# A decoder's last masked attention and its quantised layer as one phase

### Which function is being tuned?

```python
def _L1_xattn_ref(query, key, value, attention_mask):
    scores = jnp.einsum('bqd,bkd->bqk', query, key) * scale
    scores = jnp.where(causal[None, :, :], neg_inf, scores)
    scores = jnp.where(key_pad, neg_inf, scores)
    attn = jax.nn.softmax(scores, axis=-1)
    return jnp.einsum('bqk,bkd->bqd', attn, value)

def _L1_ffn_ref(x, clip_x, clip_down, w_gate, w_up, w_down):
    def _act_fake_quant(x, clip_factor):
        scale = jax.nn.sigmoid(clip_factor) * jnp.max(jnp.abs(x)) / QMAX
        return jnp.clip(_ste_round(x / scale), -QMAX - 1.0, QMAX) * scale
    def _weight_fake_quant(w):
        scale = jnp.max(jnp.abs(w), axis=1, keepdims=True) / QMAX
        return jnp.clip(_ste_round(w / scale), -QMAX - 1.0, QMAX) * scale
    xq = _act_fake_quant(x, clip_x[0])
    gate = jnp.einsum('bsh,ih->bsi', xq, _weight_fake_quant(w_gate))
    up = jnp.einsum('bsh,ih->bsi', xq, _weight_fake_quant(w_up))
    h = _act_fake_quant(jax.nn.silu(gate) * up, clip_down[0])
    return jnp.einsum('bsi,hi->bsh', h, _weight_fake_quant(w_down))

x = x + _L1_xattn_ref(_layernorm(x), ctx_1024, ctx_1024, mask_BxS2_ik1)
x = x + _L1_ffn_ref(_layernorm(x), ...)      # I = 352 hidden units
```

### Which lines change?

The two phases become one, `tail_phase`, with every loop unrolled. Statistics are taken by block, for the masked attention (s = 0) three blocks ahead, for the quantised layer (s = 1) one block behind, right after a block's residual. ScalarE normalises in place of VectorE, with -mean*rstd as bias. GpSimd takes the powers by block, the multiplication of the exponentials by 1/sum, the quantising of the weights, of x from the second block on, a third of h, and the last addition; ScalarE takes another third of h. SyncE loads the first context block, then the weights, then the rest of the context, into four buffers. PV and the bf16 transposes have two PSUM banks; gate, up and down share banks with the attention. The weights are transposed within the fourth block. In the diff removed lines are left out (they are in the functions above).

```diff
+        ctxT = sb("ctxT", [P, AHEAD, TOK])
+        ctxK = sb("ctxK", [T, AHEAD, BB, C])
...
+        xT_ps = ps("xT", [P, 512])
+        S_ps = [ps(f"S{i}", [P, 512]) for i in range(2)]
+        ET_ps = ps("ET", [P, 512])
+        PV_ps = [ps(f"PV{i}", [P, 512]) for i in range(2)]
+        T_ps = [ps(f"T{i}", [P, 1024], BF16) for i in range(2)]
+        G_ps = S_ps
+        U_ps = [ET_ps, PV_ps[0]]
+        D_ps = [xT_ps, PV_ps[1]]
...
+            def power(s, nb):
+                pool.wait_ge(var_ready[s], nb + 1)
+                if nb >= 1:
+                    pool.wait_ge(xn_ready if s == 0 else XN_ready, nb)
+                nc.gpsimd.tensor_tensor(rstd[s][:], var_eps[s][:], minus_half[:], ALU.pow).then_inc(rstd_ready[s], 1)
+            def normalise_e(nb):
+                pool.wait_ge(rsum_ready, nb + 1)
+                e = E[:, nb % 2]
+                nc.gpsimd.tensor_tensor(e, e, rsum[:, nb % 2, :].unsqueeze(2).broadcast_to([P, UB, T]), ALU.mult)\
+                    .then_inc(en_ready, 1)
...
+            def quantise_x(blk):
+                if blk >= 2:
+                    pool.wait_ge(xq_ready, blk - 1)
+                t = tx[:, blk % 2, :]
+                nc.gpsimd.tensor_scalar(t, XN[:, units(blk), :].rearrange("p u c -> p (u c)"), inv[:, 0:1], MAGIC,
+                                        ALU.mult, ALU.add).then_inc(tx_steps, 1)
+                pool.wait_ge(tx_steps, blk * 2 - 1)
+                nc.gpsimd.tensor_scalar(t, t, MAGIC - QMAX - 1.0, MAGIC + QMAX, ALU.max, ALU.min).then_inc(tx_steps, 1)
+            def quantise_h(blk):
+                if blk >= 2:
+                    pool.wait_ge(hq_ready, blk - 1)
+                nc.gpsimd.tensor_scalar(th[:, blk % 2, TOK:2 * TOK], HT[:, 1, blk * TOK:(blk + 1) * TOK], inv[:, 1:2], MAGIC,
+                                        ALU.mult, ALU.add).then_inc(th_ready[1], 1)
+            def add_residual(blk):
+                pool.wait_ge(y_scaled, blk + 1)
+                y3 = y[:, blk % 2, :].rearrange("p (u c) -> p u c", c=C)
+                nc.gpsimd.tensor_tensor(y3, y3, k.X[:, units(blk), :], ALU.add).then_inc(y_ready, 1)
...
+            power(0, 0)
+            power(0, 1)
+            quantise_rows(0)
+            power(0, 2)
+            quantise_rows(1)
+            normalise_e(0)
+            for blk in range(NB):
+                if blk + 3 < NB:
+                    power(0, blk + 3)
+                if blk + 1 < NB:
+                    normalise_e(blk + 1)
+                if blk >= 1:
+                    power(1, blk - 1)
+                if blk == 1:
+                    quantise_down()
+            power(1, NB - 1)
+            whole(0)
+            pool.wait_ge(scale_steps, 2)
+            for blk in range(1, NB):
+                quantise_x(blk)
+            whole(1)
+            pool.wait_ge(scale_steps, 4)
+            quantise_h(0)
+            quantise_h(1)
+            for blk in range(NB):
+                if blk + 2 < NB:
+                    quantise_h(blk + 2)
+                add_residual(blk)
...
+            transpose_x(0)
+            transpose_x(1)
+            pe.wait_ge(pad_ready, 1)
+            scores(0)
+            for blk in range(NB):
+                if blk + 1 < NB:
+                    scores(blk + 1)
+                transpose_e(blk)
+                if blk + 2 < NB:
+                    transpose_x(blk + 2)
+                weigh_values(blk)
+                if blk == 3:
+                    transpose_weights()
+            pe.wait_ge(wt_ready, 2)
+            turn_xq(0)
...
+            def normalise(s, nb):
+                act.wait_ge(centre_ready[s], nb + 1)
+                if s == 0 and nb >= 2:
+                    act.wait_ge(xnT_ps, nb - 1)
+                for u in range(UB):
+                    dst = XN[:, nb * UB + u, :] if s else xn[:, nb % 2, u, :]
+                    last = nc.scalar.activation(dst, k.X[:, nb * UB + u, :], ACT.Identity, bias=centre[s][:, u:u + 1],
+                                                scale=rstd[s][:, u:u + 1])
+                last.then_inc(XN_ready if s else xn_ready, 1)
...
+            def quantise_h(blk):
+                if blk >= 2:
+                    act.wait_ge(hq_ready, blk - 1)
+                nc.scalar.activation(th[:, blk % 2, 0:TOK], HT[:, 0, blk * TOK:(blk + 1) * TOK], ACT.Copy, bias=MAGIC,
+                                     scale=inv[:, 1:2]).then_inc(th_ready[0], 1)
+            def take_magic_h(blk):
+                act.wait_ge(clipped, blk + 1)
+                if blk >= 2:
+                    act.wait_ge(d_ps, blk - 1)
+                nc.scalar.activation(hq[:, blk % 2, :], th[:, blk % 2, :], ACT.Copy, bias=-MAGIC).then_inc(hq_ready, 1)
...
+            normalise(0, 0)
+            evacuate_xT(0)
+            normalise(0, 1)
+            evacuate_xT(1)
+            exponentials(0)
+            normalise(0, 2)
+            for blk in range(NB):
+                evacuate_e(blk)
+                if blk + 1 < NB:
+                    exponentials(blk + 1)
+                if blk + 2 < NB:
+                    evacuate_xT(blk + 2)
+                if blk >= 2:
+                    normalise(1, blk - 2)
+                if blk + 3 < NB:
+                    normalise(0, blk + 3)
+                if blk == 0:
+                    act.wait_ge(w_in, 16 * N_WEIGHTS)
+                    nc.scalar.activation(sig[:], clip[:], ACT.Exp, scale=-1.0).then_inc(sig_exp, 1)
+                if blk == 4:
+                    evacuate_weights()
+            normalise(1, NB - 2)
+            normalise(1, NB - 1)
+            take_magic_x(0)
             act.wait_ge(gu_ready, 1)
...
+            def statistics(s, nb):
+                if s:
+                    dve.wait_ge(x_done, nb + 1)
                 for u in range(UB):
+                    last = nc.vector.bn_stats(stats[s][:, u, :], k.X[:, nb * UB + u, :])
+                last.then_inc(stats_done[s], 1)
+                dve.wait_ge(stats_done[s], nb * 2 + 1)
+                for u in range(UB):
+                    last = nc.vector.bn_aggr(mv[s][:, u, :], stats[s][:, u, :])
+                last.then_inc(stats_done[s], 1)
+                dve.wait_ge(stats_done[s], nb * 2 + 2)
+                nc.vector.tensor_scalar(var_eps[s][:], mv[s][:, :, 1], EPS, None, ALU.add).then_inc(var_ready[s], 1)
+            def centres(s, nb):
+                dve.wait_ge(rstd_ready[s], nb + 1)
+                if nb >= 1:
+                    dve.wait_ge(XN_ready if s else xn_ready, nb)
+                nc.vector.scalar_tensor_tensor(out=centre[s][:], in0=mv[s][:, :, 0], scalar=-1.0, in1=rstd[s][:],
+                                               op0=ALU.mult, op1=ALU.mult).then_inc(centre_ready[s], 1)
...
+            def sums(nb):
+                p = nb % 2
+                dve.wait_ge(e_ready, nb + 1)
+                nc.vector.tensor_reduce(row_sum[:], E[:, p], AX.X, ALU.add).then_inc(sum_done, 1)
+                if nb >= 2:
+                    dve.wait_ge(en_ready, nb - 1)
+                dve.wait_ge(sum_done, nb + 1)
+                nc.vector.reciprocal(rsum[:, p, :], row_sum[:]).then_inc(rsum_ready, 1)
...
+            def quantise_h(blk):
+                if blk >= 2:
+                    dve.wait_ge(hq_ready, blk - 1)
+                nc.vector.tensor_scalar(th[0:LAST, blk % 2, 2 * TOK:3 * TOK], HT[0:LAST, 2, blk * TOK:(blk + 1) * TOK], inv[0:LAST, 1:2], MAGIC,
+                                        ALU.mult, ALU.add).then_inc(th_ready[2], 1)
+            def clip_h(blk):
+                for c in range(NC):
+                    dve.wait_ge(th_ready[c], blk + 1)
+                t = th[:, blk % 2, :]
+                nc.vector.tensor_scalar(t, t, MAGIC - QMAX - 1.0, MAGIC + QMAX, ALU.max, ALU.min).then_inc(clipped, 1)
...
+            statistics(0, 0)
+            dve.wait_ge(mask_in, 16)
+            nc.vector.tensor_scalar(pad[:], mask[:], 0.0, NEG, ALU.is_equal, ALU.mult).then_inc(pad_ready, 1)
+            centres(0, 0)
+            statistics(0, 1)
+            centres(0, 1)
+            weight_scales()
+            statistics(0, 2)
+            centres(0, 2)
+            subtract_max(0)
+            sums(0)
+            for blk in range(NB):
+                if blk + 1 < NB:
+                    subtract_max(blk + 1)
+                if blk >= 2:
+                    centres(1, blk - 2)
+                if blk + 3 < NB:
+                    statistics(0, blk + 3)
+                if blk >= 1:
+                    add_residual(blk - 1)
+                if blk + 1 < NB:
+                    sums(blk + 1)
+                if blk >= 3:
+                    magnitude_x(blk - 3)
+                if blk + 3 < NB:
+                    centres(0, blk + 3)
+                if blk >= 1:
+                    statistics(1, blk - 1)
+                if blk == 3:
+                    sigmoids()
+            centres(1, NB - 2)
+            add_residual(NB - 1)
+            statistics(1, NB - 1)
```

(227 more changed lines are left out.)

529 lines of the change are left out of this document (126 added, 403 removed).

### What does the profiler show before the change?

How to read it: one execution, slowest core, us unless ns; L and a number is a source line. 1 busy time by engine, 2 the same in 40 slices (tenths; PEclk the granted TensorE clock), 3 DMA queues, 4 the chain that set the end, 5 groups by cost and what they waited for, 6 DMA issues and landing times. The chain is left out here.

```text
span 1295.5 us, 39531 instructions
## 1 busy us (share of the span) xinstructions
PE 1035.7 (80%) x14827; PEld 838.1 (65%) x14828; DVE 892.4 (69%) x2134; ACT 548.0 (42%) x877; POOL 549.5 (42%) x686
## 2 busy tenths in 40 slices
PE   2999968999935779999975999999999994661453
PEld 1566654666634679999974888888888884441112
DVE  1778764878643934444426999999999986337787
ACT  1556634666511046666632444444444442110343
POOL 3323314434220033333315888888888773103000
PEclk9999976999955579999996999999999998555555
DMA  3000000000061011111121000000000001110002
GB/s 87 2 3 0 2 24 19 18 9 9 2 228 40 0 33 49 47 47 48 46 73 45 16 11 13 10 11 11 10 12 10 9 0 35 47 52 17 1 0 65
DMA packets 33367, 37.54 MB, mean 29 GB/s; under 512 B 6344, under 2 KB 26507, under 8 KB 32908
## 3 DMA queue, kind: packets, MB, share of 16 engines
q1 hardware_dynamic: 28942, 27.64, 6.9%
q0 software_dynamic: 4352, 8.92, 2.7%
HBM read 27.63 MB, written 8.91 MB: 28 GB/s over the span
## 5 line engine op out<-in xcount | busy, mean ns | idle before, releaser
L1167 POOL DMA_INDIRECT e_x<-xn_rows,e_where x72 | 68.5, 951 | 202.8 <-DVE e_where L1148 116.9
L1137 DVE COPY e_y<-e_Y_ps 128x128 f32<-128x128 f32 x72 | 21.0, 291 | 109.3 <-PE e_Y_ps L1104 109.3
L1324 POOL TENSOR_TENSOR a_E<-a_E,a_rsum 128x512 f32<-128x512 f32 x64 | 66.7, 1042 | 50.7 <-DVE a_rsum L1688 50.7
L262 POOL TENSOR_SCALAR a_KX<-a_KT,a_of_head 128x512 f32<-128x512 f32 x64 | 43.0, 696 | 85.7 <-ACT a_KT L454 85.7
L1094 PE MATMUL e_G_ps<-e_xT,e_gate_here 128*128 128x128 f32 x576 | 77.9, 279 | 0.5 <-ACT e_up_here L1057 0.5
L1094 PE MATMUL e_U_ps<-e_xT,e_up_here 128*128 128x128 f32 x576 | 77.1, 277 | 0.0
L262 POOL TENSOR_SCALAR x_KX<-x_KT,x_of_head 128x512 f32<-128x512 f32 x64 | 43.1, 698 | 78.8 <-issue 49.9
L1104 PE MATMUL e_Y_ps<-m_down_w,e_hT 128*128 x576 | 76.0, 275 | 0.2 <-DVE e_hT L1155 0.2
L1056 ACT ACTIVATE e_gate_here<-m_gate_w 128x512 f32 x72 | 45.4, 630 | 70.7 <-PEq L85 44.9
L1094 PEld LDWEIGHTS e_G_ps<-e_xT,e_gate_here 128*128 128x128 f32 x576 | 71.7, 196 | 0.7 <-ACT e_up_here L1057 0.7
L1094 PEld LDWEIGHTS e_U_ps<-e_xT,e_up_here 128*128 128x128 f32 x576 | 71.2, 194 | 0.0
(11 more groups left out here) (302 smaller groups left out, 2838.9 us busy)
## 6 DMA issues: line engine op xcount, KB each, us to landing
slot_out<-e_y SPq DMA_DIRECT2D x72, 64.0 KB
x_ctxT<-in_ctxT SPq DMA_DIRECT2D x16, 256.0 KB
m_gate_w<-in_L_ffn_gate_w SPq DMA_DIRECT2D x1, 2048.0 KB
m_up_w<-in_L_ffn_up_w SPq DMA_DIRECT2D x1, 2048.0 KB
m_down_w<-in_L_ffn_down_w SPq DMA_DIRECT2D x1, 2048.0 KB
xn_rows<-r_xn SPq DMA_DIRECT2D x8, 256.0 KB
x_ctxK<-in_ctxK SPq DMA_DIRECT2D x8, 256.0 KB
out_x<-q_y SPq DMA_DIRECT2D x8, 256.0 KB, 2.2
```

What stands on the lines that cost most here:

```text
L262: last = nc.gpsimd.tensor_scalar(KX[:, p, :, h * T:(h + 1) * T], src, of_head[:, h:h + 1], 1.0, ALU.mult, ALU.mult)
L1167: nc.gpsimd.indirect_dma_start(out=x[:, j, :], out_offset=None, in_=k.xn_rows, in_offset=bass.IndirectOffsetOnAxis(ap=where[:, j, :], axis ...
L1324: nc.gpsimd.tensor_tensor(e, e, rsum[:, g % 2, :].unsqueeze(2).broadcast_to([P, GH * UB, T]), ALU.mult)\
```

### How fast was the old version?

| what | value |
|---|---|
| time, median of 3 | 1297.98 us (1297.2 to 1299.01) |
| profiled execution | 1297.34 us, span 1295.5 us |
| 1088 to 1180 us, busy | PE 46.25, DVE 43.07, ACT 12.07, POOL 13.33 us |
| 1180 to 1220 us, busy | PE 7.82, DVE 32.74, ACT 8.74, POOL 8.79 us |
| 1220 to 1257 us, busy | PE 22.32, DVE 30.57, ACT 19.73 us |
| 1257 to 1295.5 us, busy | PE 12.45, DVE 29.64, ACT 11.87 us |
| granted TensorE clock in all four | 0.50 |
| masked block, VectorE, mean of one | row maximum and subtraction 424 ns each, row sum 409, reciprocal 178, residual 691 |
| statistics of 32 units, VectorE | 6.28 us, aggregation 2.22 us |
| magnitude of XN, a block | 685 ns |
| power on GpSimd, 128x4 | 1130 ns |

### What did the forecast say?

The prediction took the kernel, where the change acts, to be bound by order, not by a full engine. Gains of 38 us (attention), 6 (gate and up) and 8 (down) sum to 52, giving 1246 us, 8 in 10 between 1231 and 1262.

### Faster or slower?

Change in run time: -3.8%.

| | before | after |
|---|---|---|
| time, median | 1298.49 us | 1248.93 us (1246.69 to 1251.44) |
| ratio, 95% interval | | 0.9618 (0.9597 to 0.9638) |
| profiled span | 1295.5 us | 1245.6 us |

A forecast was written before the change was run, and what follows sets the result against it.

The forecast's parts named there:

- The blocks are bound by the order of work and by the context: Masked attention to first scale: order and 17.8 us of context waits bind, not a full engine; 119.5 us becomes 82, 38 less.
- the block, put at 7.3 us: Masked attention: with four context buffers and some handover, each of eight blocks takes 7.3 us, where they repeated every 9.56 us.
- The start: Masked attention: about 17 us until the first exponentials are normalised, since weight scales and row quantising stand ahead of them.
- the end: Behind the attention's blocks: 6 us of last statistics, power, XN and magnitude.
- Gate and up lose about 6 us: Gate and up stage: VectorE loses quantise_x (3.8 and 3.4 us), and about 6 us go.
- Down loses about 8 us: Down stage: two of three scalings leave VectorE, additions go to GpSimd; near 2.4 us a block instead of 3.6.
- The strongest way to a slower kernel: Attention blocks: in-order waits chain four engines at 17 us a block; kernel takes about 1305 us; chance of slower 0.03.
- The 141 us: Length of the stretch from first statistics to first scale if the four engines' waits chain each block into one series.
- the sum of 52 us: Whole kernel: total gain foreseen, from 38 us in attention, about 6 in gate and up, about 8 in down.

### Why was the prediction right in its sum and wrong in two of its terms?

The main cause of the gain is that TensorE's blocks no longer wait and no longer have long stretches of VectorE alone behind them. Two parts carry it, and both were isolated. Four context buffers: given to the kernel before alone, they took 18.6 us from it (1297.05 to 1278.5 us); taken from the changed kernel, they cost 20.4 us. And the second layer norm inside the blocks: put behind the blocks again it cost 14.3 us (1263.25 against 1248.93 us). The two make some 33 us of the 49.6. The rest was not tried alone, and its causes are argued and not shown: the weights' scales and quantising, which took VectorE 5.8 us behind the blocks before (1184.0 to 1189.8 us); the normalisation moved to ScalarE and the multiplication by 1/sum moved to GpSimd; and the gate and up stage, 4.2 us shorter.

Point by point:

- *The blocks are bound by the order of work and by the context, and 119.5 us from the first statistics to the first scale would become 82.* Right in kind, and undersized: it became 74.2 us, 45.3 less instead of 38. The term that was off is the block, put at 7.3 us: the work was counted as 6.2 us of VectorE and 5.8 of TensorE, and a guess at the handover was added. Measured are 5.81 us from residual to residual, in which VectorE is busy for 4.8 us and TensorE for 4.9 (five blocks, 29.05 us); the work of the two overlaps, and no handover comes on top. The start was near (17 us foreseen, 18.5 to the first normalisation of exponentials); the end was 9.4 us instead of 6, of which 2.9 us are GpSimd's wait ahead of its all-reduce, the maximum over all partitions.
- *Gate and up lose about 6 us, since VectorE no longer quantises x.* Measured: 4.2 us. From the first product on the stage took 32.5 us where it took 44.3 before, a gain beyond the one foreseen. But the first product came 13.5 us behind the scale instead of 5.9, because TensorE turns block 1 ahead of block 0's matmuls, and GpSimd, which now quantises block 1, began 6.3 us after the scale was there. With plain operations in the all-reduces' place GpSimd began 0.1 us after it, and the first product came 7.8 us behind the scale.
- *Down loses about 8 us, at 2.4 us a block instead of 3.6.* This step failed: the stage takes 38.7 us, where it took 37.7 before. GpSimd began its third of h 6.5 us after the scale and everything waited for it; and the period is 3.02 us, since VectorE's scaling of 96x512 takes 1.49 us beside GpSimd's addition and 0.48 us alone, so that VectorE has 1.49 + 0.96 + 0.68 us a block (the records overlap by 0.1 us). The prediction counted VectorE at its lone durations and gave GpSimd's scaling and addition no time at all. With the addition back on VectorE the scaling fell to 0.66 us on average, and yet the time stayed (ratio to the kernel before 0.9607 against 0.9618): GpSimd's own scaling grew to 1.81 us, and the period was 2.94 us.
- *The strongest way to a slower kernel, four engines chained block by block at 17 us.* It did not occur: a block took 5.81 us, and TensorE was busy for 37.29 of 47.2 us in the blocks. The 141 us named for the stretch do not add up either: eight blocks at 17 us, with the forecast's own 17 us of start and 6 us of end, make 159.

That the sum of 52 us met the measured 49.9 us of the span is in part luck, because the terms' errors nearly offset one another: 7 us more in the attention, 2 less in gate and up, 9 less in down. What cut the second and third was for the most part not foreseen at all: 15.1 us of the time after are GpSimd's changes between its ordinary operations and the all-reduce (1233.8 us with plain operations in the all-reduces' place, which leaves out the maxima over the partitions); by the trace 2.9 us of them lie in the attention, 6.3 in gate and up and 6.5 in down. In the kernel before, the same two all-reduces cost nothing of the kind: the first had 14.5 us of idle GpSimd ahead of it and no GpSimd instruction but the second behind it, and each began 0.1 us after its input:

```profile
1207.16 0.38 POOL L2130 PARTITION_ALL_REDUCE q_all_max<-q_all_max  x1 [14.50 <-DVE q_all_max L2279]
1258.06 0.35 POOL L2130 PARTITION_ALL_REDUCE q_all_max<-q_all_max  x1 [50.52 <-DVE q_all_max L2279]
```

The Trainium skill, GPSIMD Engine Reference, Instruction dispatch, says that the first call to a freshly loaded kernel of GpSimd pays a load of approximately 6 us with no visible instruction in the profile. The trace agrees with 5.72 us of idle time ahead of the first all-reduce, and has the way back as well, at 6.74 and 6.93 us; that these gaps are such loads is not shown, only that they go with the all-reduces.

On the pairs of VectorE and GpSimd: the Trainium skill, SBUF — State Buffer, Who interferes with whom, says that an instruction of VectorE in a 2-port mode, or one with two SBUF inputs beside a GpSimd instruction that reads SBUF, contends with GpSimd for a shared pair of ports, and that the second one waits for the first. The trace agrees for a chain of three instructions in the down stage. GpSimd's addition (1226.49 us, 2.05 us long, 1.26 alone) began 0.02 us behind VectorE's clipping (1226.47 to 1227.43 us) and ended 1.11 us behind it; VectorE's scaling (1227.34 us, 1.49 us long, 0.48 alone) ended 0.29 us behind the addition. By these times the clipping held up the addition, and the addition held up the next scaling. Which mode VectorE ran in no run here shows.

### What carries over to other kernels?

Look at which transfer starts only when a buffer is released inside the loop: two more buffers were worth some 19 us here, by themselves. Work that stands between two loops can be laid one block behind the first loop, at a price (5.8 us in the loop, against 21.3 us more behind it), but whatever is moved to GpSimd must be checked for two things: an all-reduce between its ordinary operations, which here left 6 to 7 us of idle GpSimd each way (where GpSimd had been idle for 14.5 or 17.65 us before the all-reduce, it began 0.1 us after its input), and the duration beside VectorE, not alone.

### What did the runs show of the hardware that was not expected?

GpSimd's duration for one input depends on more than the elements: over the same 128x512, maximum and minimum with two constants (L1965) take 2.8 times as long as multiplication by a column and addition of a constant (L1962). The groups of the kernel after, with three over 128x352 from the weights: multiplication by a column and addition (L1946), maximum and minimum (L1948), subtraction and multiplication with two constants (L1950):

```profile
L1965 POOL TENSOR_SCALAR t_tx<-t_tx 128x512 f32<-128x512 f32 x7 | 13.5, 1924 | 0.6
...
L1962 POOL TENSOR_SCALAR t_tx<-t_XN,t_inv 128x512 f32<-128x512 f32 x7 | 4.8, 693 | 9.8 <-issue 6.7 <-ACT t_xq L2169 2.7
...
L1950 POOL TENSOR_SCALAR t_wd_q<-t_w_t 128x352 bf16<-128x352 f32 x1 | 1.4, 1410 | 0.1
L1948 POOL TENSOR_SCALAR t_w_t<-t_w_t 128x352 f32<-128x352 f32 x1 | 1.4, 1392 | 0.1
...
L1946 POOL TENSOR_SCALAR t_w_t<-t_w_down,t_w_inv 128x352 f32<-128x352 f32 x1 | 0.6, 564 | 0.0
```

The first maximum and minimum of L1965 (at 1168.36 us, 1.97 us) ran while VectorE was idle, so it is not the neighbour. It is not maximum and minimum alone either, as subtraction and multiplication with two constants took 1.41 us where maximum and minimum took 1.39. Every slow one-input instruction of GpSimd here has two constants, and every fast one a column among its operands; whether that is the cause no run here isolates. The Trainium skill, GPSIMD Engine Reference, Engine selection, has one-input operations of GpSimd at roughly line rate. The trace comes near for multiplication by a column and addition (0.69 us, where VectorE takes 0.49 for the same operation on a block of x) and differs for maximum and minimum (1.92 us, where VectorE takes 0.43).

TensorE's granted clock rose twice inside the blocks for a short while and fell again (near 1119 and near 1132.5 us). Busy time and clock around the first rise in the kernel after:

```profile
1112.00:1118.00 6.00, 6.00 (x46) 4.67 (x45) 5.24 (x27) 3.22 (x8) 3.13 (x4) 0.50 0.37 119
1118.50:1121.50 3.00, 2.37 (x35) 1.70 (x34) 1.99 (x10) 2.36 (x6) 2.92 (x3) 0.93 0.19 50
1122.50:1128.00 5.50, 4.68 (x31) 3.52 (x32) 4.88 (x26) 4.68 (x11) 2.14 (x4) 0.50 0.10 29
```

From 1112 to 1118 us TensorE was busy throughout at 0.50 (1.2 GHz), then the clock was 0.93 on average for 3 us (most of it at 2.4 GHz), and after TensorE had waited 1.88 us for the exponentials it was 0.50 again. What that brought was small: the PV matmuls of that block took 1.21 us instead of 1.97.
